# A conv and mixture-of-experts block: expert work over sorted tokens in blocks, in place of every expert over every token

## The chip, the cores and the metric

The program runs on one core of one Trainium2 chip. The metric is the device time of one execution in microseconds (us); lower is better. The engines are named as in the profile: PE is the matmul engine (TensorE; PEld its weight loads), DVE the vector engine, ACT the scalar engine, POOL the GpSimd engine, and SP the engine that only issues transfers. Every engine works off its own instruction list strictly in order and waits on semaphores.

## The reference, cut to what matters

```python
# x: (4, 256, 64, 64) float32
x = x + deform_conv(ln_over_channels(x))      # 9 taps, each sample bilinear from 4 corners, weight 256x256 per tap
t = tokens(x)                                 # 16384 tokens of 256
z = layernorm(t)
logits = z @ router_w.T                       # 8 experts
rw, re = top_k(softmax(logits), 2); rw = rw / sum(rw)
out = z
for e in range(8):
    h = gelu(z @ w1[e] + b1[e])               # 256 -> 256
    out = out + combine[:, e:e+1] * (h @ w2[e] + b2[e])
result = t + out
```

Each token has non-zero weights `combine` for two of the eight experts only.

## The kernel before, in words

The 16384 tokens are cut into 32 groups of 512 (four tiles of 128 tokens). The kernel is a software pipeline over iterations i; in an iteration several stages work, each on another group: A (load x, normalise over channels, make rows), T (write the rows into a patch table in DRAM), P (offset convolution, sample positions and weights), B (gather, blend and convolve), M (router and experts) and O (the last expert products of the group and the output). The lags are in L59: B runs from i = 8 to 39, M from 9 to 40, O from 10 to 41.

An iteration has 18 steps j, one for each pair of samples (36 samples per group: 4 tiles by 9 taps). The order in which each engine takes its parts is written out by hand, by step.

- **Gather and blend.** POOL issues one indirect gather per sample (L424), 128 rows of 4 KB from the patch table, into a ring of six buffers; a gather waits until the sample six places before it is blended. ACT multiplies the first corner (L453), DVE adds the other three (L598, six instructions per pair). POOL also computes four reciprocal roots per group (L388, L390), each of which waits for DVE to finish a tile (L613 to L619) and stands in POOL's order between two gathers.
- **Convolution.** PE transposes the pair (L872). ACT rounds the result to `fp32r` (L460), DVE takes the remainder (L608), and PE multiplies in three `fp32r` products, high by high, high by low and low by high (L897): 36 samples x 2 channel halves x 3 = 216 matmuls of 256 columns per group. It adds x in the same bank (L890) and DVE finishes the tile.
- **Experts.** Stage M transposes the normalised group z (L965), splits it likewise into `fp32r` parts, computes the logits (L974, L976) and the two best experts on DVE with an exponential on ACT (L484). Then every expert works on all 512 tokens: 96 `fp32r` matmuls of 512 columns (L908), 16 gelu instructions of 512 columns on ACT (L466), 64 plain float32 matmuls of 256 columns (L919), and 32 DVE instructions that add a tile's result times its weight (L635). Sixteen of the 18 steps carry one such first product and two tiles of a second one.
- **Output.** Stage O transposes the sum (L991), adds the second bias (L994), and SP stores it (L354).
- **Start.** In iterations 1 and 2 the weights are loaded through staging buffers and split into high and low parts by ACT (L559) and DVE (L843). L1012 is the offset convolution, plain float32 with 512 columns.

```python
for cc in range(CC):
    for n, (x, w) in enumerate(PARTS):        # PARTS = ((0, 0), (0, 1), (1, 0))
        ins = nc.tensor.matmul(dst, sampT[x][:, j % TRING, h, cc], convw[w][:, k, cc],
                               start=False, stop=(k == TAPS - 1 and cc == CC - 1 and n == 2), ...)
```

## Time and profile before

| | |
|---|---|
| time before, median of 3 runs | 3256.8 us (3249.12 to 3257.75) |
| the profiled execution's own time | 3251.36 us |
| its span, first to last instruction | 3249.5 us |
| mean granted PE clock | 0.987 of 2.4 GHz |
| busy share | PE 96%, PEld 84%, DVE 85%, ACT 47%, POOL 44% |
| chain of waits that ended last | PE 75%, DMA 10%, DVE 6%, issue 3% |
| memory traffic | 708.19 MB, 218 GB/s |

Busy time of an engine is the time covered by its instructions; instructions of one engine can overlap, so the sum of single durations can exceed it. One matmul of plain float32 leaves two records, one of `fp32r` or a transpose leaves one. "Idle before" is the engine's idle time just ahead of a group of instructions, with what released it.

### The profile page before, as it was taken

The page shows a single profiled execution, that of the slowest core. Times are in us where ns is not written, and L with a number is a line of the kernel's source. Part 1 is how long each engine was busy: PE and PEld are TensorE (multiplying, and loading weights), DVE is VectorE, ACT ScalarE, POOL GpSimd, SP SyncE. Part 2 cuts the span into 40 slices and gives each one's busy share as a digit, 9 for nine tenths or more (in the row PEclk, how much of TensorE's full clock was granted, in tenths as well). Part 3 has the DMA queues.
Part 4 walks back from the last instruction along what each step waited for, and adds up shares of the span by engine and source line. Part 5 has one row for each costly group of instructions (what it writes and reads, how often), then busy time and mean ns, then how long its engine had stood idle before and what let it go on. Part 6 is the DMA issues. An engine that isn't in the chain of part 4 may idle for free.

```text
span 3249.5 us, 60154 instructions
## 1 busy us (share of the span) xinstructions
PE 3113.1 (96%) x18880; PEld 2728.9 (84%) x18880; DVE 2774.1 (85%) x7667; ACT 1512.2 (47%) x2902; POOL 1414.4 (44%) x1547
## 2 busy tenths in 40 slices
PE   3669999999999999999999999999999999999999
PEld 2358888888888898888888888888888899888987
DVE  3688988988898888898888898898888898888883
ACT  2344444444444454454444444444444444444442
POOL 1254444444444444445444445444444444444540
PEclk8789999999999999999999999999999999999999
DMA  7776666666666766666766666666666666666660
GB/s 226 242 268 205 221 220 227 227 230 212 219 224 220 240 232 213 229 213 226 236 221 217 228 215 226 231 227 227 211 211 222 207 214 233 220 212 218 230 205 14
DMA packets 226580, 708.19 MB, mean 218 GB/s; under 512 B 26624, under 2 KB 59800, under 8 KB 226140
## 3 DMA queue, kind: packets, MB, share of 16 engines
q0 software_dynamic: 165888, 604.05, 55.2%
q1 hardware_dynamic: 60380, 100.30, 9.5%
q8 instruction: 156, 2.56, 0.3%
q14 instruction: 156, 1.28, 0.1%
HBM read 644.75 MB, written 59.51 MB: 217 GB/s over the span
## 4 chain that ended last, share of the span: by engine, by line
PE 75%; DMA 10%; DVE 6%; issue 3%; SPq 1%; ACT 1%; POOL 1%; DVEq 0%; POOLq 0%; ACTq 0%
PE ps_y L919 22%; PE ps_conv L897 19%; PE ps_h L908 19%; DMA patch<-patch_table,idx 8%; PE ps_t L872 6%; PE ps_m L1012 4%; DVE samp L598 4%; DMA patch_table<-xn 2%; PE ps_m L991 1%; PE ps_m L976 1%; PE ps_m L974 1%; PE ps_conv L890 1%; ACT samp L453 1%; DVE acc L635 1%; PE ps_m L1034 1%
## 5 line engine op out<-in xcount | busy, mean ns | idle before, releaser
L598 DVE SCALAR_TENSOR_TENSOR samp<-patch,w_dve,samp 128x256 f32<-128x256 f32 x3456 | 1472.8, 479 | 143.1 <-ACT samp L453 139.4
L424 POOL DMA_INDIRECT patch<-patch_table,idx x1152 | 1227.3, 1065 | 829.1 <-DVE samp L598 549.3
L919 PE MATMUL ps_y<-w2s,hT 128*128 128x256 f32 x4096 | 968.5, 380 | 0.9 <-DVE acc L635 0.6
L919 PEld LDWEIGHTS ps_y<-w2s,hT 128*128 128x128 f32 x4096 | 772.7, 190 | 122.9 <-issue 4.5
L897 PE MATMUL ps_conv<-convw_hi,sampT_hi 128*128 128x256 f32 x2304 | 734.0, 319 | 0.0
L453 ACT ACTIVATE samp<-patch,w_act 128x256 f32<-128x256 f32 x1152 | 542.7, 504 | 307.4 <-DMA patch<-patch_table,idx 304.8
L460 ACT CAST sampT_hi<-ps_t 128x512 fp32r<-128x512 f32 x576 | 335.2, 582 | 710.4 <-PE ps_t L872 710.1
L897 PE MATMUL ps_conv<-convw_hi,sampT_lo 128*128 128x256 f32 x2304 | 650.0, 282 | 0.0
L897 PE MATMUL ps_conv<-convw_lo,sampT_hi 128*128 128x256 f32 x2304 | 649.4, 282 | 0.0
L635 DVE SCALAR_TENSOR_TENSOR acc<-ps_y,comb,acc 128x256 f32<-128x256 f32 x1024 | 462.7, 479 | 129.7 <-PE ps_y L919 125.2
L466 ACT ACTIVATE hT<-ps_h,b1s 128x512 f32<-128x512 f32 x512 | 351.8, 687 | 367.6 <-PE ps_h L908 343.2
L897 PEld LDWEIGHTS ps_conv<-convw_hi,sampT_hi 128*128 128x128 f32 x2304 | 438.2, 190 | 20.6 <-issue 13.8
L897 PEld LDWEIGHTS ps_conv<-convw_lo,sampT_hi 128*128 128x128 f32 x2304 | 438.2, 190 | 20.3 <-issue 12.4
L908 PE MATMUL ps_h<-zT_hi,w_hi 128*128 128x512 f32 x1024 | 450.2, 440 | 0.2
L608 DVE TENSOR_TENSOR sampT_lo<-ps_t,sampT_hi 128x512 fp32r<-128x512 f32 x576 | 394.5, 685 | 57.8 <-ACT sampT_hi L460 55.7
L897 PEld LDWEIGHTS ps_conv<-convw_hi,sampT_lo 128*128 128x128 f32 x2304 | 436.4, 189 | 0.0
L872 PE MATMUL ps_t<-ident,samp 128*128 128x128 f32 x2304 | 350.8, 275 | 62.3 <-DVE samp L598 62.0
L908 PE MATMUL ps_h<-zT_lo,w_hi 128*128 128x512 f32 x1024 | 405.3, 396 | 0.0
L908 PE MATMUL ps_h<-zT_hi,w_lo 128*128 128x512 f32 x1024 | 404.3, 395 | 0.0
L388 POOL TENSOR_SCALAR ve_b<-mv_b 128x1 f32<-128x1 f32 x128 | 32.8, 256 | 790.3 <-DVE mv_b L619 790.3
L872 PEld LDWEIGHTS ps_t<-ident,samp 128*128 128x128 f32 x2304 | 265.4, 141 | 73.4 <-DVE samp L598 59.3
L908 PEld LDWEIGHTS ps_h<-zT_lo,w_hi 128*128 128x128 f32 x1024 | 192.9, 188 | 46.2
(128 smaller groups left out, 2556.9 us busy)
## 6 DMA issues: line engine op xcount, KB each, us to landing
patch_table<-xn SPq DMA_DIRECT2D x128, 256.0 KB, 5.2
patch<-patch_table,idx POOLq DMA_INDIRECT x1152, 5.5
xa<-xg SPq DMA_DIRECT2D x32, 512.0 KB, 5.5
xb<-xg SPq DMA_DIRECT2D x32, 512.0 KB, 4.1
out<-xa SPq DMA_DIRECT2D x32, 512.0 KB, 5.2
patch_table<-patch SPq DMA_DIRECT2D x6, 1430.0 KB
patch<-conv_w SPq DMA_DIRECT2D x9, 256.0 KB, 4.1
patch<-w SPq DMA_DIRECT2D x8, 256.0 KB, 5.7
```

What stands on the lines that cost most here:

```text
L424: nc.gpsimd.indirect_dma_start(patch[:, s % GRING], None, table, bass.IndirectOffsetOnAxis(idx[s // PAIRS][:, s % PAIRS:s % PAIRS + 1], 0) ...
L453: nc.scalar.activation(samp[:, s % SRING], patch[:, s % GRING, 0:C], ACT.Copy, scale=w_act[:, s:s + 1]).then_inc(s_first, 1)
L460: nc.scalar.copy(sampT[0][:, j % TRING], ps_t[j % 2][:]).then_inc(s_sampT, 1)
L466: nc.scalar.activation(hT[:, e % 2, fc], ps_h[:], ACT.Gelu, bias=b1s[:, e, fc:fc + 1]).then_inc(s_g, 1)
L598: ins = nc.vector.scalar_tensor_tensor(samp[:, s % SRING], src, w_dve[:, c - 1, s:s + 1], samp[:, s % SRING], ALU.mult, ALU.add)
L608: nc.vector.tensor_tensor(sampT[1][:, j % TRING], ps_t[j % 2][:], sampT[0][:, j % TRING].bitcast(F32), ALU.subtract).then_inc(s_low, 1)
L635: nc.vector.scalar_tensor_tensor(acc[:, t], ps_y[use % 2][:, 0:C], comb[:, t, e:e + 1], acc[:, t], ALU.mult, ALU.add).then_inc(s_acc, 1)
L872: ins = nc.tensor.transpose(ps_t[j % 2][:, h, cc], samp[:, (2 * j + h) % SRING, cc * PT:(cc + 1) * PT], ident[:])
L897: ins = nc.tensor.matmul(dst, sampT[x][:, j % TRING, h, cc], convw[w][:, k, cc], start=False, stop=(k == TAPS - 1 and cc == CC - 1 and n = ...
L908: ins = nc.tensor.matmul(ps_h[:], w1s[w][:, e, cc, fc * PT:(fc + 1) * PT], zT[x][:, cc], start=(cc == 0 and n == 0), stop=(cc == CC - 1 an ...
L919: ins = nc.tensor.matmul(ps_y[use % 2][:, 0:C], hT[:, e % 2, fc, t * PT:(t + 1) * PT], w2s[:, e, fc], start=(fc == 0), stop=(fc == CC - 1))
L1012: ins = nc.tensor.matmul(ps_m[0:96], offw[:, cc, ky].rearrange("p x o -> p (x o)"), src, start=(n == 0), stop=(n == 5))
```

## The change

**Products.** The `fp32r` parts go: the convolution, the router and both expert products become plain float32 matmuls. The convolution has 72 of them per group. The remainders on DVE and the staging of split weights go too.

**Experts on their own tokens.** The 32 groups are taken in ten chunks (3, 4, 4, 4, 4, 4, 3, 2, 2, 2 groups). For each group DVE finds the two best experts, PE counts the tokens' ranks within each expert (products with a triangular and an all-ones matrix), and DVE computes a row number for each token and choice. The share of the two experts comes from one tanh of the gap between the two best logits; the exponential goes. POOL scatters the four tiles of z twice to rows of a DRAM tensor `z_rows` (eight indirect writes of 128 rows of 1 KB). When a chunk is complete, DVE lists its blocks (128 rows of one expert each; a chunk of n groups always has 8n + 7 of them, 326 in all, a fixed number that covers the worst split), POOL writes zero rows behind the last token of each expert (eight indirect writes), and the blocks run, one begun per step and none in every third step while stage B is active.

For a block, SP reads its row number into a register and fetches it (128 KB), PE transposes it (2), ACT reads the expert's number into a register and copies that expert's first weights (128x512) and the transposed block (128x256); PE does four float32 matmuls of 128 columns; ACT reads the number again and does two gelu instructions of 128 columns; PE reads the number into a register and does two float32 matmuls of 256 columns; ACT copies the result (128x256), SP stores it (128 KB) to a DRAM tensor.

When a chunk's blocks are stored, its groups are joined, one per iteration: iterations 16 to 18 and 21 to 49. POOL gathers the two results of each tile (eight indirect reads), SP loads z + x of the group, which stage M had stored to DRAM (512 KB each way), DVE adds the eight products with the shares, and the output goes as before, in steps 10 to 17. Six more iterations (44 to 49) than the blocks need only join.

```diff
+CHUNKS = (3, 4, 4, 4, 4, 4, 3, 2, 2, 2)
+BLOCKS = [SLOTS * n + E - 1 for n in CHUNKS]
...
+        ready = (FIRST[c] + n - 1 + LAG_M + 1) * PAIRS + 6
+        for _ in range(BLOCKS[c]):
+            step = max(step + 1, ready)
+            while step // PAIRS < last_b and step % 3 == 2:
+                step += 1
+            begins.append(step)
+        done = (step + 9) // PAIRS + 1
+        for _ in range(n):
+            joins.append(max(done, joins[-1] + 1 if joins else 0))
...
+BEGINS, JOINS = plan()
+HIDDEN, RESULT, STORED = 2, 4, 5
+FETCH = 3
...
+                def fetch_block(b):
+                    c = chunk_of_block(b)
+                    sp.wait_ge(s_blk, c + 1)
...
+                    sp.wait_ge(s_zin_t, count(b - ZRING + 1))
+                    row = sp.value_load(block_z[0:1, b:b + 1], min_val=0, max_val=sum(REGION) - PT)
+                    sp.dma_start(zin[:, b % ZRING], z_rows[bass.ds(row, PT), :]).then_inc(s_zin[b % ZRING], 16)
...
+                def spread(k):
+                    pool.wait_ge(s_slot, m + 1)
+                    pool.wait_ge(s_z, TILES * m + TILES)
+                    choice, t = k // TILES, k % TILES
+                    nc.gpsimd.indirect_dma_start(
+                        z_rows, bass.IndirectOffsetOnAxis(slot[:, m, choice, t:t + 1], 0),
+                        z[:, m % 2, t], None).then_inc(s_scat[m % 2], 16)
...
+                    if s < ZROWS // ZDMAS and chunk_over:
+                        fill_ends(s)
+                    if 4 <= s < 4 + 2 * SLOTS and s % 2 == 0 and on["O"]:
+                        collect((s - 4) // 2)
...
+                    if 27 <= s < 27 + SLOTS and on["M"]:
+                        spread(s - 27)
...
+                def take_block(b):
+                    e = expert_of(b)
+                    act.wait_ge(s_h, count(b - WRING + 1))
+                    nc.scalar.copy(w1e[:, b % WRING].unsqueeze(1), w1s[:, bass.ds(e, 1)]).then_inc(s_w1e, 1)
+                    act.wait_ge(s_zin_t, b + 1)
+                    nc.scalar.copy(zinT[:, b % WRING], ps_f[:, 0]).then_inc(s_zinT, 1)
+
+                def hidden_block(b):
+                    e = expert_of(b)
+                    act.wait_ge(s_h, b + 1)
+                    act.wait_ge(s_y, count(b - HRING + 1))
+                    for fc in range(CC):
+                        ins = nc.scalar.activation(hT[:, b % HRING, fc], ps_f[:, 1, fc], ACT.Gelu,
+                                                   bias=b1s[:, bass.ds(e, 1), fc])
+                    ins.then_inc(s_g, 1)
...
-                def low_parts(j):
...
-                            for n, (x, w) in enumerate(PARTS):
-                                ins = nc.tensor.matmul(dst, sampT[x][:, j % TRING, h, cc], convw[w][:, k, cc],
...
+                            ins = nc.tensor.matmul(dst, sampT[:, j % TRING, h, cc], convw[:, k, cc],
...
+                def take_block(b):
+                    pe.wait_ge(s_zin[b % ZRING], 16 * (b // ZRING) + 16)
+                    pe.wait_ge(s_zinT, b)
+                    pe.wait_ge(s_g, begun(BEGINS[b] - HIDDEN + 1))
...
+                def hidden_block(b):
+                    pe.wait_ge(s_zinT, begun(BEGINS[b] + HIDDEN))
+                    pe.wait_ge(s_w1e, b + 1)
+                    pe.wait_ge(s_g, b)
...
+                def result_block(b):
+                    pe.wait_ge(s_blk, chunk_of_block(b) + 1)
+                    e = pe.value_load(block_e[0:1, b:b + 1], min_val=0, max_val=E - 1)
+                    pe.wait_ge(s_g, b + 1)
+                    pe.wait_ge(s_yout, b)
...
+                def mix_tile(t):
+                    o = JOINS.index(i)
+                    if t == 0:
+                        dve.wait_ge(s_sum_in, 16 * (o + 1))
+                    dve.wait_ge(s_ygot[t], 16 * TOP * (o + 1))
+                    nc.vector.scalar_tensor_tensor(acc[:, t], ygot[:, 0, t], share[:, o, 0, t:t + 1], acc[:, t],
+                                                   ALU.mult, ALU.add).then_inc(s_half, 1)
...
```

On each engine a step takes its parts in this order: PE transposes the sample pair, then the result of the block begun four steps earlier, the hidden product of the one begun two steps earlier, the parts of the other stages, the convolution of the pair before, and last the transposes of the block that begins. ACT takes the first corner of the next pair, rounds off the transposed pair, then result, gelu and the two copies of the beginning block.

## Rows read from the trace of the kernel before

**Rows 1.** The page: busy time of each engine, and the chain that ended last.

```profile
PE 3113.1 (96%) x18880; PEld 2728.9 (84%) x18880; DVE 2774.1 (85%) x7667; ACT 1512.2 (47%) x2902; POOL 1414.4 (44%) x1547
...
PE 75%; DMA 10%; DVE 6%; issue 3%; SPq 1%; ACT 1%; POOL 1%; DVEq 0%; POOLq 0%; ACTq 0%
```

**Rows 2.** Stretches: PE, PEld, DVE, ACT, POOL busy, granted clock, DMA share, GB/s.

```profile
50.00:100.00 50.00, 24.70 (x84) 13.32 (x84) 24.55 (x103) 15.18 (x35) 3.78 (x6) 0.74 0.84 229
...
1000.00:1100.00 100.00, 100.00 (x619) 88.36 (x618) 89.93 (x250) 48.98 (x95) 46.82 (x53) 1.00 0.64 217
```

**Rows 3.** One line of DVE, one instruction per group: ns, first and last start.

```profile
L800 DVE TENSOR_TENSOR acc<-x,z x32: 1224/1226/1227, 252.1 to 3197.3; 128x1024 f32<-128x1024 f32 x32
```

**Rows 4.** Timeline of PE in one step: start us, length us, line, instructions.

```profile
1507.26 0.28 PE L897 MATMUL ps_conv<-convw_lo,sampT_hi 128*128 128x256 f32 x1
...
1507.38 0.28 PE L897 MATMUL ps_conv<-convw_hi,sampT_lo 128*128 128x256 f32 x1
...
1508.21 0.60 PE L872 MATMUL ps_t<-ident,samp 128*128 128x128 f32 x4
...
1508.56 0.48 PE L908 MATMUL ps_h<-zT_hi,w_hi 128*128 128x512 f32 x1
...
1510.04 1.89 PE L919 MATMUL ps_y<-w2s,hT 128*128 128x256 f32 x8
...
1511.76 2.74 PE L1012 MATMUL ps_m<-chan,offw 128*96 128x512 f32 x6
```

**Rows 5.** Costliest groups by line: count, busy us, mean ns, idle before.

```profile
L598 DVE SCALAR_TENSOR_TENSOR samp<-patch,w_dve,samp 128x256 f32<-128x256 f32 x3456 | 1472.8, 479 | 143.1 <-ACT samp L453 139.4 <-issue 0.2
...
L424 POOL DMA_INDIRECT patch<-patch_table,idx x1152 | 1227.3, 1065 | 829.1 <-DVE samp L598 549.3 <-issue 267.0 <-DMA patch_table<-xn 6.5
...
L453 ACT ACTIVATE samp<-patch,w_act 128x256 f32<-128x256 f32 x1152 | 542.7, 504 | 307.4 <-DMA patch<-patch_table,idx 304.8 <-issue 1.1
...
L635 DVE SCALAR_TENSOR_TENSOR acc<-ps_y,comb,acc 128x256 f32<-128x256 f32 x1024 | 462.7, 479 | 129.7 <-PE ps_y L919 125.2
...
L608 DVE TENSOR_TENSOR sampT_lo<-ps_t,sampT_hi 128x512 fp32r<-128x512 f32 x576 | 394.5, 685 | 57.8 <-ACT sampT_hi L460 55.7
...
L460 ACT CAST sampT_hi<-ps_t 128x512 fp32r<-128x512 f32 x576 | 335.2, 582 | 710.4 <-PE ps_t L872 710.1
...
L466 ACT ACTIVATE hT<-ps_h,b1s 128x512 f32<-128x512 f32 x512 | 351.8, 687 | 367.6 <-PE ps_h L908 343.2 <-ACT w_act L474 23.1
```

**Rows 6.** Timeline of POOL: two consecutive gathers, and the first one of all.

```profile
1563.47 0.95 POOL L424 DMA_INDIRECT patch<-patch_table,idx  x1 [0.30 <-issue]
...
1564.72 0.94 POOL L424 DMA_INDIRECT patch<-patch_table,idx  x1 [0.30 <-issue]
...
134.84 1.21 POOL L424 DMA_INDIRECT patch<-patch_table,idx  x1 [8.36 <-issue]
```

**Rows 7.** The gathers of L424, from issue to landing.

```profile
DMA to landing us min/median/max: 3.9/5.5/8.4
```

**Rows 8.** Who waited for whom: us in total, times, longest.

```profile
POOL ve_b L388 <- DVE mv_b L619: 790.3, 128, 14.9
...
DVE samp L598 <- ACT samp L453: 139.4, 206, 4.3
...
SPq L354 <- ACT xa L521: 1490.1, 32, 78.3
```

**Rows 9.** Timeline of DVE: step 4 of iterations 8 and 9, start of 40.

```profile
158.50 0.19 DVE L764 COPY w_dve<-w_ring 128x54 f32<-128x54 f32 x1
...
236.71 0.19 DVE L764 COPY w_dve<-w_ring 128x54 f32<-128x54 f32 x1
...
3171.68 0.69 DVE L608 TENSOR_TENSOR sampT_lo<-ps_t,sampT_hi 128x512 fp32r<-128x512 f32 x1 [1.66 <-ACT sampT_hi L460]
```

**Rows 10.** DMA queues: packets, MB, share of 16 engines' span.

```profile
q0 software_dynamic: 165888, 604.05, 55.2%
...
q1 hardware_dynamic: 60380, 100.30, 9.5%
```

More of the change, by code:

```diff
@@ new lines, with constant_columns @@
+NBLOCKS = sum(BLOCKS)
+MOST = max(CHUNKS)
+KMOST, BMOST = TILES * MOST, max(BLOCKS)
+ZPART = PT // E
+ZROWS = PT // ZPART
+ZDMAS = ENT // C
+ZRING, WRING, HRING, YRING = 4, 3, 3, 3
+def constant_columns():
+    widths = (("tri", PT), ("ones", PT), ("eidx", TILES * E), ("low", E * E), ("k128", KMOST),
+              ("tix", BMOST), ("own", E), ("zoff", ZROWS // ZDMAS))
+    at, out = 0, {}
+    for name, width in widths:
+        out[name] = (at, at + width)
+        at += width
+    return out, at
@@ new lines, in build @@
+        place = sb("place", [PT, E])
+        placed = sb("placed", [PT, E])
+        zrow = sb("zrow", [PT, 1])
+        zidx = sb("zidx", [PT, ZROWS // ZDMAS], I32)
+        more = sb("more", [PT, E, KMOST])
+        blocks = sb("blocks", [PT, E])
+        upto = sb("upto", [PT, E, E])
+        ends = sb("ends", [PT, E])
+        starts = sb("starts", [PT, E])
+        shift = sb("shift", [PT, E])
+        shifts = sb("shifts", [PT, MOST, TOP, TILES, E])
+        shift_f = sb("shift_f", [PT, MOST, TOP, TILES])
@@ L212, in build @@
         s_y = sem("s_y")
[L213 removed]
+        s_yout = sem("s_yout")
+        s_ystore = [sem(f"s_ystore{i}") for i in range(YRING)]
+        s_ygot = [sem(f"s_ygot{i}") for i in range(TILES)]
+        s_half = sem("s_half")
+        s_mix = sem("s_mix")
+        s_ct_t = sem("s_ct_t")
+        s_ct = sem("s_ct")
         s_o_t = sem("s_o_t")
@@ new lines, in iterate, with block_at, chunk_of_block, joined_before @@
+        def iterate(body):
+            for i in range(last):
+                body(i, active(i))
+        begins_at = {step: b for b, step in enumerate(BEGINS)}
+        def block_at(i, j, phase):
+            return begins_at.get(i * PAIRS + j - phase)
+        def chunk_of_block(b):
+            return max(c for c in range(len(CHUNKS)) if BLOCK0[c] <= b)
+        def joined_before(i):
+            return sum(at < i for at in JOINS)
+        def begun(step):
+            return sum(at < step for at in BEGINS)
@@ L274, in count, with ranked_by, ends_chunk, stores_in @@
+        def ranked_by(i):
+            return min(max(i - LAG_M + 1, 0), groups)
+        def ends_chunk(m):
+            return m + 1 in FIRST
+        def stores_in(ring, b):
+            return len(range(ring, b + 1, YRING))
         def count(value):
-            return max(value, 0) if isinstance(value, int) else value
+            return max(value, 0)
         def tile_of(s):
```

828 lines of the change are left out of this document (456 added, 372 removed).

## Prediction

> **What bounds it now.** I read the page first: PE is busy 96% of the span and makes up 75% of the chain that ended last, DVE is next at 85%, ACT and POOL are under half [rows 1]. The stretches say that this holds all through the middle: PE 100 of 100 us at full clock, DVE 90, DMA engines at 0.64 of their time [rows 2]. The distance between the first and last group's L800, divided by 31, is the price of a group: (3197.3 - 252.1) / 31 = 95.0 us [rows 3]. The kernel is thus 135 us up to the first gather [rows 6], 32 x 95.0 = 3040 (rounding included), and 78 us from iteration 40 to the end (3249.5 - 3171.7) [rows 9].
>
> **What a product costs.** The starts in the timeline of PE, not the lengths, are the prices [rows 4]. `fp32r`, 256 columns: one each 0.119 us. `fp32r`, 512 columns: six in 1508.56 to 1510.04, 0.247 each. Plain float32, 256 columns: eight records (four matmuls) in 1510.04 to 1511.76, so 0.43 per matmul. A transpose: four in 0.35, 0.088 each. So three `fp32r` products cost 0.357 and the one plain product that replaces them 0.43: this half of the change is a loss on PE.
>
> **PE per group.** Now: convolution 216 x 0.119 = 25.7; first expert products 96 x 0.247 = 23.7; second 64 x 0.43 = 27.5; the remaining 18 of 95 is everything else. After: convolution 72 x 0.43 = 31.0. A block is 2 transposes (0.18), four plain matmuls of 128 columns and two of 256 (0.86). No row has a plain matmul of 128 columns; its two records take at least two transposes' 0.176 and at most the 0.43 of 256 columns. I take 0.24, two records at the 0.119 spacing that goes with a weight load. A block is then 2.0 us, and 326 / 32 = 10.2 blocks make 20.4 per group. The rest is 18 plus about 1.5 (the bias product is plain now, and ranks are counted). Sum 71 us, against 95. The saving is real, but 24 us is what PE could give, not what the kernel gets.
>
> **DVE per group.** 2774.1 busy now [rows 1]. Out go the remainders, 394.5 (L608), and the expert sums, 462.7 (L635) [rows 5], and about 75 of small remainders. In come eight additions per join (256 x 0.45 = 116) and about 60 for the block lists, ten times some 20 short instructions. That leaves 2020, 63 per group. DVE is no longer near the bound.
>
> **ACT per group.** 47 now (1512.2 / 32) [rows 1]. Gelu at 512 columns goes (11.0) and with the exponential two table loads (about 2.6). A block adds: weights copy 0.58 as L460, three pieces of 256 columns (transposed block, result, gelu in two halves) at 0.50 to 0.69 as L453 and L466 [rows 5]: 2.2 us, 22 per group. Sum 56 without the register reads.
>
> **Register reads.** Two on ACT, one on PE and one on SP per block, each in front of the work that needs it. No row shows one. The lower bound is nothing, since the read can run while the instruction ahead of it executes; the upper is the 0.94 us that POOL takes over 128 indices [rows 6]. I take 0.3 exposed, nearest to the 0.30 that a sequencer needs between two gathers [rows 6]: 6 us on ACT (62) and 3 on PE (74). SP has the room: it now waits 1490 us for L354 alone [rows 8], and fetches three steps ahead.
>
> The Trainium skill (Runtime: NRT & Kernel Launch, Instruction fetch mechanics) gives about 200 ns per register loaded from HBM; by that the reads would be hidden on ACT, and the sum would be some 100 us less.
>
> **POOL and the gather loop: the next bound.** In iteration 8 PE has no expert work yet, and still step 4 of iteration 8 to step 4 of iteration 9 takes 236.71 - 158.50 = 78.2 us [rows 9]. That is the loop of the six-buffer ring: a pair is blended, POOL issues the next gathers 1.25 apart [rows 6], they land 5.5 after issue (3.9 to 8.4) [rows 7], ACT takes 0.50, DVE six pieces [rows 5]; and four times a group POOL stands waiting for DVE to finish a tile, 790.3 / 128 = 6.2 us each [rows 8]. Today this loop hides below PE's 95.
>
> Into this loop the change puts eight scatters (behind the wait of sample 27, between the last nine gathers) and eight result gathers (between samples 4 and 18), all in POOL's order. Each is an indirect transfer of 128 rows; I price it as a gather, (1227.3 + 267.0) / 1152 = 1.30 us with its gap [rows 5]. POOL's own work becomes 52 x 1.30 + 6 = 74 us. Ends of the range: all of it fills POOL's waits, and the group stays at 78 (or falls to 75, since DVE's 0.69 per pair for L608 leaves the loop); or all of it adds, 78 + 16 x 1.30 = 99. Walked through: from the wait of sample 27 to sample 33 twelve indirect transfers (15.6 us) stand where six (7.8) stood, and the blend of step 16 comes about 5 us later; in steps 2 to 8, 20 of them and the tile's root (28.5 us) stand against about 26 that the loop needs, which costs some 3 once landings are added. PE in steps 2 to 10 has six blocks, both offset convolutions, logits and transposes, about 43 us where the loop would take 40: 3 more. With 1 us for dearer landings that is 90 us for an iteration with blocks, scatters and a join.
>
> There are 22 such iterations (16 to 18, 21 to 39). Iterations 12 to 15, 19 and 20 have no join: 84. Iterations 8 to 11 have no blocks: 80.
>
> **The end.** From iteration 40 the blocks of the last two chunks still run, 18 + 18 + 15 steps. There a step is a chain: hidden product 0.96, gelu 0.7, weights copy 0.58, block copy 0.5, the read 0.3, and four handovers, 3.6 us; 51 steps are 184. Then seven joins, each waiting for the one before to free its buffer: load 4 (the lower end of a gather's landing), eight additions 3.8, transposes, bias and two copies some 4, so 12: 84. With the last store 270 us, against 78 today. Scattered rows and chunks are paid for here.
>
> **The start.** The first gather waits for eight chained groups, not for the weight split; 135 stays.
>
> **DMA.** Added: scatters, result gathers, block fetches and stores of 1 KB rows, 152 MB; z + x out and back 34; zero rows 21. 207 MB at the gathers' rate (604.05 MB in 55.2% of the span [rows 10]) is 614 us of 16 engines; by packets at the other queue's rate (60380 in 9.5%) some 168,000 are 860. With today's 2125 that is 2740 to 2990, 85 to 93% of the span. It doesn't end the chain, but landings lengthen.
>
> **Sum.** 135 + 4 x 80 + 6 x 84 + 22 x 90 + 270 = 3209 us of span, 3211 as time, against 3251.4 of the profiled execution. The median of the runs is 5 us above that execution: 3216, 1.2% faster. A difference under 0.3% can't be told from none here.
>
> **Rivals.**
> - **The loop swallows it** (0.18): scatters and result gathers fill POOL's waits, a group costs 80 or less in all. For it: POOL idles 25 of 78 us in iteration 8. Against: both stand exactly where gathers are late. 135 + 4 x 78 + 28 x 80 + 250 = 2937; say 2945.
> - **ACT becomes the bound** (0.20), the slower side. Place: the register read ahead of the gelu and the one ahead of the weights copy. If both are exposed at 0.94, a step with a block costs ACT 1.6 for the pair, 2.2 + 0.3 + 1.9 for the block, two of three steps, and 0.5 of other work: 97 us a group, and 4.6 a step at the end. 135 + 320 + 28 x 97 + 300 = 3470. It decides from about 0.6 us exposed per read, where a group passes 90. ACT also ends a step only after PE's last transposes of it, so it has no lead to spend.
> - **The clock** (0.10). While PE was busy 24.7 of 50 us its mean granted clock was 0.74 [rows 2]. With 71 to 74 us of work in 90, a clock of 0.8 brings PE itself to 92, and near 0.74 to 100: 3550. The Trainium skill (TensorE: Matmul & The Clock Gate, HAM oscillation) has an engine that waits on data between bursts fall back to 1.2 GHz. Against: the gaps are spread over every step.
> - **DMA** (0.10). At 93% share landings go from 5.5 to the 8.4 seen at worst; two or three exposed ones in each half of a group add 7: 28 x 7 more, 3400.
> - That the change doesn't do what it says is no case of weight: 326 blocks are fixed by the chunks, whatever the tokens choose.
>
> **Chances and range.** The forecast's own case has 0.42, between 3100 and 3310, as a group costs 87 to 93. Faster: the loop's 0.18, and most of the forecast's (0.29), and a little of the others, 0.49. Same: 0.07. Slower: 0.44. Cases of both signs are that close because break-even is a group at 91.3. The range goes from the first rival to the second, 2960 to 3480.
>
> **What would show it.** Right: L598's waits for the gathers far above today's 139 us [rows 8] as DVE falls to about 62%; PE at 75 to 80% busy; POOL 65%; groups 88 to 92 us apart with joins and near 80 before block one; 270 us behind the last convolution. Wrong: convolution matmuls not 0.43 apart; a scatter's record much longer or shorter than 0.94; ACT idle ahead of gelu or copies by "issue" of about a microsecond; a mean clock under 0.95 in the middle; groups evenly under 82.

## The result, and the profile after

The changed kernel takes 3501.1 us (median of 4 runs, 3495.0 to 3505.4) against 3253.7 us before (4 runs, 3249.1 to 3257.8): a ratio of 1.0762, 95% interval 1.0738 to 1.0786. It is 7.6% slower, where 1.2% faster was forecast, and 21 us above the end of the forecast's range.

The page of the changed kernel: busy time of each engine, the clock by slice, the DMA queues, the chain that ended last.

```profile
PE 2732.9 (78%) x14164; PEld 2135.0 (61%) x14164; DVE 2091.7 (60%) x6501; ACT 1662.6 (48%) x3937; POOL 1947.6 (56%) x2097
PEclk8898889998999989998999989998999999999975
...
q0 software_dynamic: 193664, 681.68, 58.4%
q1 hardware_dynamic: 163596, 219.56, 18.4%
...
PE 26%; DMA 24%; DVE 15%; issue 12%; POOL 7%; ACT 3%; ACTq 1%; SPq 1%; POOLq 0%; DVEq 0%
```

PE fell from 96% to 78%, DVE from 85% to 60% [rows 1], and nothing took their place: no engine is near full, and the chain that ended last goes from hand to hand. The span of this execution is 3496.3 us. It falls apart into three pieces, of which the second ends where DVE starts to blend its last pair of samples. In DVE's timelines, before and after, that is:

```profile
3165.77 2.46 DVE L598 SCALAR_TENSOR_TENSOR samp<-patch,w_dve,samp 128x256 f32<-128x256 f32 x6
...
3172.89 2.07 DVE L764 SCALAR_TENSOR_TENSOR samp<-patch,w_dve,samp 128x256 f32<-128x256 f32 x5 [1.81 <-ACT samp L609]
```

The first gather is issued at 137.5 us (134.8 before). From there to the last blend it takes 3035 us, 3031 before. From the last blend to the end it takes 323 us, 84 before. (The forecast's 78 [rows 9] is counted from a later instruction.) Nearly the whole loss against the kernel before, 240 of 247 us of span, lies in the end. The forecast had the groups over at 135 + 320 + 504 + 1980 = 2939 us and the end at 270: against it the groups end 234 us late and the end is 53 longer.

Windows of the changed kernel (columns as in [rows 2]; the third is a stretch in which blocks run, the fourth block steps behind the last gather, the fifth late joins, the sixth nearly all groups together).

```profile
50.00:100.00 50.00, 20.80 (x75) 11.81 (x76) 15.46 (x72) 10.26 (x22) 2.53 (x4) 0.67 0.86 253
350.00:450.00 100.00, 69.31 (x312) 53.80 (x312) 69.46 (x223) 36.84 (x79) 59.33 (x63) 0.85 0.72 241
1000.00:1100.00 100.00, 88.94 (x486) 70.89 (x484) 65.78 (x201) 57.40 (x139) 61.05 (x67) 0.97 0.83 288
3245.00:3365.00 120.00, 80.69 (x455) 63.15 (x455) 7.23 (x16) 60.23 (x159) 16.83 (x18) 0.99 0.33 103
3380.00:3490.00 110.00, 46.68 (x105) 18.51 (x106) 23.56 (x53) 11.05 (x19) 45.81 (x48) 0.50 0.36 115
...
500.00:3100.00 2600.00, 2165.88 (x11530) 1723.42 (x11529) 1692.77 (x5223) 1337.39 (x3199) 1580.89 (x1699) 0.94 0.82 278
```

At 350 us there are no blocks yet: PE is busy 69 of 100 us, DMA share 0.72, and a group still takes 90 us, where the forecast had 80. So it was not only block work that made groups long. The price of a group is again read from one DVE instruction per group, z + x (for [rows 3]):

```profile
L1024 DVE TENSOR_TENSOR s_sum<-x,z x32: 1206/1210/1219, 247.4 to 3204.2; 128x1024 f32<-128x1024 f32 x32
```

The starts are 95.4 us apart in the mean. One by one: 88 to 92 in the first three (scatters, no or few blocks), 91 to 95 with blocks, 94.6 to 98.8 in most with a join, and three of 106.2, 102.6 and 107.3 at the image boundaries.

Who waited for whom (us in total, times, longest; for [rows 8]), and the gathers with the new transfers of POOL (for [rows 5]):

```profile
DVE samp L764 <- ACT samp L609: 910.5, 529, 12.4
ACT samp L609 <- DMA patch<-patch_table,idx: 824.0, 544, 8.5
POOL ve_b L498 <- DVE mv_b L778: 404.1, 122, 11.0
POOL patch L574 <- DMA patch_table<-xn: 31.8, 7, 10.7
...
L574 POOL DMA_INDIRECT patch<-patch_table,idx x1152 | 1192.1, 1035 | 652.2 <-issue 333.9 <-DVE samp L764 173.2 <-DMA y_rows<-yout 76.4
L525 POOL DMA_INDIRECT z_rows<-z,slot x256 | 271.9, 1062 | 102.4 <-issue 68.3 <-DVE slot L860 27.6 <-DVE samp L764 6.4
L545 POOL DMA_INDIRECT ygot<-y_rows,yslot x256 | 256.5, 1002 | 229.4 <-DVE acc L931 154.2 <-issue 71.6 <-DMA y_rows<-yout 1.8
```

DVE waits 910 us for the first corner (139 before) and ACT 824 us for gathers (305 before [rows 5]). Gathers land 5.9 us after issue (5.5 before [rows 7]), so they are issued late far more than they are slow. POOL's timeline shows why, in the last half of a group without blocks:

```profile
354.66 0.23 POOL L498 TENSOR_SCALAR ve_b<-mv_b 128x1 f32<-128x1 f32 x1 [2.64 <-DVE mv_b L778]
354.97 0.57 POOL L500 TENSOR_TENSOR rs_b<-ve_b,minus_half 128x1 f32<-128x1 f32 x1
355.74 1.11 POOL L525 DMA_INDIRECT z_rows<-z,slot  x1 [0.20 <-issue]
357.15 1.10 POOL L574 DMA_INDIRECT patch<-patch_table,idx  x1 [0.31 <-issue]
358.55 1.01 POOL L525 DMA_INDIRECT z_rows<-z,slot  x1 [0.30 <-issue]
...
374.49 1.19 POOL L525 DMA_INDIRECT z_rows<-z,slot  x1 [0.31 <-issue]
375.98 0.95 POOL L574 DMA_INDIRECT patch<-patch_table,idx  x1 [0.30 <-issue]
383.69 0.26 POOL L498 TENSOR_SCALAR ve_b<-mv_b 128x1 f32<-128x1 f32 x1 [6.76 <-DVE mv_b L778]
384.04 0.57 POOL L500 TENSOR_TENSOR rs_b<-ve_b,minus_half 128x1 f32<-128x1 f32 x1
384.85 1.07 POOL L574 DMA_INDIRECT patch<-patch_table,idx  x1 [0.25 <-DMA patch_table<-xn]
```

From 355.74 to 375.98 scatters (L525) and gathers (L574) alternate, one pair of them in 2.7 us, with no more than 0.3 us between two: eight samples in 20 us where eight gathers alone take 10. And when the gather of the last sample is out at 376.9, POOL stands 6.76 us at the root (L498) of a tile that DVE finishes in step 16, while buffers are free (the samples whose buffers the next group's first gathers take were blended at 373.3) and those gathers could go.

### The profile page after: what moved, and what is told of

Read it like the earlier page. It is cut to its first block, busy times and chain, and to the rows that moved or that the text cites. A ratio compares the mean times of both kernels' runs of the same rounds, so it can differ in the third digit from the quotient of the medians.

```text
span 3496.3 us, 57766 instructions
## 1 busy us (share of the span) xinstructions
PE 2732.9 (78%) x14164; PEld 2135.0 (61%) x14164; DVE 2091.7 (60%) x6501; ACT 1662.6 (48%) x3937; POOL 1947.6 (56%) x2097
## 4 chain that ended last, share of the span: by engine, by line
PE 26%; DMA 24%; DVE 15%; issue 12%; POOL 7%; ACT 3%; ACTq 1%; SPq 1%; POOLq 0%; DVEq 0%
DMA patch<-patch_table,idx 22%; DVE samp L764 11%; PE ps_conv L1082 6%; PE ps_y L1111 5%; PE ps_f L1101 4%; PE ps_m L1166 3%; POOL patch L574 3%; PE ps_t L1058 3%; POOL z_rows L525 3%; ACT samp L609 2%; PE ps_n L1215 1%; PE ps_n L1151 1%; PE ps_f L1092 1%; DMA y_rows<-yout 1%; DMA patch_table<-xn 1%
## 5 line engine op out<-in xcount | busy, mean ns | idle before, releaser
L574 POOL DMA_INDIRECT patch<-patch_table,idx x1152 | 1192.1, 1035 | 652.2 <-issue 333.9
L1082 PE MATMUL ps_conv<-convw,sampT 128*128 128x256 f32 x4608 | 1163.4, 397 | 0.0
L1082 PEld LDWEIGHTS ps_conv<-convw,sampT 128*128 128x128 f32 x4608 | 878.7, 201 | 167.0 <-issue 57.1
L616 ACT COPY sampT<-ps_t 128x512 f32<-128x512 f32 x576 | 331.1, 575 | 260.4 <-PE ps_t L1058 259.1
L1111 PE MATMUL ps_y<-w2s,hT 128*128 x1304 | 390.3, 425 | 67.3 <-issue 64.4
L545 POOL DMA_INDIRECT ygot<-y_rows,yslot x256 | 256.5, 1002 | 229.4 <-DVE acc L931 154.2
L1101 PE MATMUL ps_f<-zinT,w1e 128*128 128x128 f32 x2608 | 357.2, 282 | 1.0 <-ACT zinT L635 0.8
L1101 PEld LDWEIGHTS ps_f<-zinT,w1e 128*128 128x128 f32 x2608 | 345.1, 198 | 14.9 <-ACT zinT L635 2.9
L525 POOL DMA_INDIRECT z_rows<-z,slot x256 | 271.9, 1062 | 102.4 <-issue 68.3
L1111 PEld LDWEIGHTS ps_y<-w2s,hT 128*128 128x128 f32 x1304 | 235.5, 201 | 147.5 <-issue 125.0
L642 ACT ACTIVATE hT<-ps_f,b1s 128x128 f32<-128x128 f32 x652 | 204.5, 365 | 142.1 <-PE ps_f L1101 132.4
L498 POOL TENSOR_SCALAR ve_b<-mv_b 128x1 f32<-128x1 f32 x128 | 32.4, 253 | 404.5 <-DVE mv_b L778 404.1
L649 ACT COPY yout<-ps_y 128x256 f32<-128x256 f32 x326 | 122.2, 375 | 102.1 <-PE ps_y L1111 98.8
```

What stands on the lines that cost most here:

```text
L525: nc.gpsimd.indirect_dma_start(z_rows, bass.IndirectOffsetOnAxis(slot[:, m, choice, t:t + 1], 0), z[:, m % 2, t], None).then_inc(s_scat[m ...
L545: nc.gpsimd.indirect_dma_start(ygot[:, choice, t], None, y_rows[c], bass.IndirectOffsetOnAxis(yslot[:, o, choice, t:t + 1], 0)).then_inc(s ...
L574: nc.gpsimd.indirect_dma_start(patch[:, s % GRING], None, table, bass.IndirectOffsetOnAxis(idx[s // PAIRS][:, s % PAIRS:s % PAIRS + 1], 0) ...
L616: nc.scalar.copy(sampT[:, j % TRING], ps_t[j % 2][:]).then_inc(s_sampT, 1)
L642: ins = nc.scalar.activation(hT[:, b % HRING, fc], ps_f[:, 1, fc], ACT.Gelu, bias=b1s[:, bass.ds(e, 1), fc])
L1082: ins = nc.tensor.matmul(dst, sampT[:, j % TRING, h, cc], convw[:, k, cc], start=False, stop=(k == TAPS - 1 and cc == CC - 1), skip_group_ ...
```

## The experiments

Each variant was run once, but for the last two with all changes, which were run four times. The changed kernel's own four runs lie 10 us apart, and the kernel before took 3253 to 3267 us beside the different variants, so differences below some 15 us decide nothing. The last blend is its start as in the timeline above, and the end is the span less that. All measured values, in us:

```
run                      time     last blend   end
changed kernel           3501.1   3172.9       323
ring9                    3489.2   3165.4       322
rootpos                  3395.3   3066.3       327
spspread                 3334.5   3010.7       322
nocollect                3467.5   3149.4       316
tmove                    3492.6   3169.6       321
late_tables              3460.9   3137.6       321
ring9_roots              3271.6   2946.7       323
six_roots_spreads        3337.6   3008.3       328
ring9_roots_spreads      3236.9   2910.9       323
corner_ahead             3275.8   2944.0       330
fixed_experts            3445.4   3156.9       287
end_joins                3433.1   3187.4       243
all_moved                3151.6   2904.7       244
all_moved_late_tables    3124.5   2879.3       243
products_only            3393.5   3306.6        85
```

**Nine buffers alone** (ring9).

```diff
-GRING = 6
+GRING = 9
-ZRING, WRING, HRING, YRING = 4, 3, 3, 3
+ZRING, WRING, HRING, YRING = 4, 2, 2, 3
```

For the space, the transposed z, z + x and the output also share one buffer here, which adds waits on ACT and DVE; all runs with nine buffers have them.

> The changed kernel with nine gather buffers in place of six (space made by two buffers instead of three for the weights copy, the transposed block and the gelu result, and one buffer shared by the transposed z, z + x and the output). Theory A: a group's 90 to 96 us are the loop of the gather ring with POOL's order of 52 indirect transfers and its root waits; nine buffers hide most of it, groups fall to 82 to 88 and the time to 3200 to 3330. Theory B: the DMA engines or ACT set the pace: groups stay within 1 us of 95 and the time at 3480 to 3510. The end behind the last gather stays at about 325 us by both.

It took 3489.2 us, which is theory B by its number. The waits of POOL in this kernel say otherwise:

```profile
POOL ve_b L498 <- DVE mv_b L781: 624.4, 125, 11.5
```

POOL's wait at the roots grew from 404 to 624 us: what three more buffers allow was given back there, since a root stands at a fixed sample of POOL's order. Whether that is the cause was left to the runs with the roots moved.

**The roots moved, six buffers** (rootpos). The third tile's root and normalisation go into the next iteration.

```diff
+                    if s == 3 and on["M"]:
+                        rsqrt_tile(2, m)
+                    if s == 9 and on["M"]:
+                        rsqrt_tile(TILES - 1, m)
                     if s == 7:
-                        if on["M"]:
-                            rsqrt_tile(TILES - 1, m)
...
-                    if s in (21, 27, 35):
-                        rsqrt_tile((21, 27, 35).index(s), g)
+                    if s in (23, 29):
+                        rsqrt_tile((23, 29).index(s), g)
```

> Still six gather buffers; POOL takes the four root computations per group two to four gathers later (after samples 23, 29, and 3 and 9 of the next group), so that none of them keeps back a gather whose buffer is free. Theory A: the wait of POOL for DVE's finished tiles is a part of the loop: groups get 3 to 6 us shorter, time 3320 to 3410. Theory B: POOL waits there only for what it would wait for anyway (a buffer): within 15 us of 3501.

3395.3 us, in theory A's range: 106 us for four root computations a group put two to four samples later, with one normalisation of DVE. The first three groups fell from 88 to 92 us to 79 to 81, with the scatters in their old place. POOL's wait at the roots, 404 us before, is all but gone:

```profile
POOL ve_b L498 <- DVE mv_b L781: 16.1, 2, 12.0
```

**The scatters off POOL** (spspread). Left out: the sorting itself, a block no longer holds its expert's tokens.

```diff
-                    if 27 <= s < 27 + SLOTS and on["M"]:
-                        spread(s - 27)
...
+                        for k in range(SLOTS):
+                            ...
+                            sp.dma_start(z_rows[row:row + PT], z[:, m % 2, t]).then_inc(s_scat[m % 2], 16)
```

> The eight scatters of z per group leave POOL's order: SP writes the same 128 rows of 1 KB each to fixed rows of the same tensor with plain transfers, and blocks fetch those rows (the block's expert no longer matches its tokens; the number of blocks, bytes and instructions stays). Theory A, POOL's order: each scatter stands in it with its full 1.3 us, the part of a group from DVE's step 11 to step 16 falls from 29.5 to about 20, groups from 95 to 85, time about 3210 to 3260. Theory B, DMA load: the bytes are the same, so groups stay at 93 to 96 and the time at 3470 to 3510.

3334.5 us. The part of a group between the finished tiles of DVE's steps 11 and 16 fell from 29.6 to 18.3 us without blocks and from 27 to 22 with them, groups by 5 on the average. The first three groups fell to 79 to 85 us, about as far as with the roots moved. With the bytes of the scatters unchanged it is POOL's order; the gain is 167 us and not the 240 to 290 of theory A. The roots stayed where they were, and POOL still waited 418 us at them.

**The result gathers left out** (nocollect; the joins add zeros for the experts).

```diff
-                    if 4 <= s < 4 + 2 * SLOTS and s % 2 == 0 and on["O"]:
-                        collect((s - 4) // 2)
```

> The result gathers are left out (eight indirect reads per join; the joins add zeros instead of the experts' results). Theory A, POOL's order: they cost their 1.3 us only where gathers are late, so less than the scatters: groups with joins fall from 95.5 by 3 to 5 us (to the 91 to 93 of the groups before the first join), and each of the joins at the end loses about 8 us (17.4 to about 10); time 3330 to 3400. Theory B: they fill waits in the loop, groups stay at 95, only the end gains some 60 us: 3430 to 3450.

3467.5 us: 24 us of the 34 in the groups (1 us per join) and 7 in the end. Both theories missed. In the loop the result gathers, between samples 4 and 18, were nearly hidden, and a late join hardly waits for them (16.3 us from one to the next in place of 17.4).

**Both together** (ring9_roots), **then the scatters moved too** (ring9_roots_spreads), **and that with six buffers** (six_roots_spreads).

```diff
-                    if 27 <= s < 27 + SLOTS and on["M"]:
-                        spread(s - 27)
+                    if s >= 32 and on["M"]:
+                        spread(s - 32)
...
+                    if s < 4 and 0 < m <= groups:
+                        spread(4 + s, m - 1)
```

> Nine gather buffers and the four root computations moved behind samples 24, 30, and 4 and 10 of the next group. Nine buffers alone gave 3489, moved roots alone with six buffers 3395. Theory A: the roots' places had tied POOL to DVE, so that more buffers could not be used; both together give more than the sum: 3300 to 3370. Theory B: what is left is a chain between ACT, PE and DVE (a step's last block copy on ACT stands ahead of the first corner two steps on): 3375 to 3395, groups with joins at 92 to 94.

> As ring9_roots, and the eight scatters of a group stand behind samples 32 to 35 and 0 to 3 of the next group (the zero fills behind 4 to 7) in place of 27 to 34. Theory A: at sample 27 POOL waits for the row numbers (DVE's step 12 or 13), which takes the whole lead of the gathers away once per group; moved, POOL's 111.7 us of waiting for the row numbers go and the time is 60 to 130 us below ring9_roots. Theory B, POOL's time: eight more transfers cost the same wherever they stand, within 20 us of ring9_roots.

> Six gather buffers, with both moves of POOL's order: roots behind samples 23, 29, and 3 and 9 of the next group (3395 alone), scatters behind 32 to 35 and 0 to 3, fills behind 4 to 7. Theory A, order first: POOL waits 111.7 us for the row numbers at sample 27, the move gives 40 to 80 us also with six buffers, time 3315 to 3355. Theory B: with six buffers there is no lead that the scatters could use, each stands in the loop with its 1.3 us wherever it is: 3375 to 3400, and it is the three more buffers that pay.

In ring9_roots the roots stand behind samples 24, 30, 4 and 10, one later than in rootpos. It took 3271.6 us, below both ranges: nine buffers gave 12 us with the old order, no more than the noise, and 124 with the new one. The scatters moved on top gave 35, between what the two theories had; with six buffers they gave 58 (3395.3 to 3337.6), as theory A had it. What POOL waited for once the roots were moved were the row numbers of the first scatter. In rootpos, from the waits of POOL:

```profile
POOL z_rows L525 <- DVE slot L863: 111.7, 30, 26.1
```

In ring9_roots:

```profile
POOL z_rows L525 <- DVE slot L866: 146.7, 31, 26.0
```

And in six_roots_spreads:

```profile
POOL z_rows L525 <- DVE slot L868: 28.1, 1, 28.1
```

All but one of these waits are gone. So order alone is worth 164 us with six buffers, and the buffers 101 more once the order lets them be used (3337.6 to 3236.9).

**The table writes** (tmove, then late_tables). SP writes the normalised group in step 12 of its own iteration.

```diff
-                    if on["T"]:
-                        d = i - LAG_T
...
+                    if j == 12 and on["A"]:
+                        write_table(i)
```

In late_tables this holds from iteration 8 on (`LAG_B <= i < groups`), and before that the old place.

> SP writes a group's rows into the patch table in step 12 of the iteration that normalises them, in place of the first step of the next one. Theory A: at the three image boundaries the gathers of the next image wait for table writes that SP issues late because it stands in its blocks' waits (iterations of 106.2, 102.6 and 107.3 us against 95 to 96); the three become 95 to 97 and the time 3465 to 3480. Rival: those iterations are long for another reason, within 5 us of 3501.

> The changed kernel with the table writes in step 12 of the group's own iteration only from iteration 8 on; in iterations 0 to 7 they stay where they were. With the writes moved in all iterations the three boundaries lost most of their 10 us each (POOL's wait for table writes went from 31.8 to 8.2 us), but the first tile was finished 19 us later (192.9 against 173.6) and the time fell by 9 only. Theory: the start lost it, because the next load of x stood behind the wait for the normalised group; then the first tile is at 173 to 176 again and the time 3465 to 3477. Rival: the start has another cause or the boundaries' time was not on the path, 3488 or more.

tmove: 3492.6 us, 9 less, within the noise, where 21 to 36 were expected. The boundaries did lose their time (periods of 100.5, 98.8 and 96.8 in place of 106.2, 102.6 and 107.3), and the start took it: the first tile of the first group was finished at 192.9 us in place of 173.6. late_tables: 171.9, and 3460.9 us. It gave 40 us, 4 more than the most expected; 23 of them lie in the three boundary groups (98.4, 97.8, 96.8), the rest in small differences elsewhere that these single runs can't assign. The wait at one such boundary in the changed kernel, in POOL's timeline, and what SP did before:

```profile
1625.47 1.06 POOL L574 DMA_INDIRECT patch<-patch_table,idx  x1 [10.68 <-DMA patch_table<-xn]
...
1604.24 0.34 SPq L468 DMA_DIRECT2D xb<-xg  x1
1616.79 0.34 SPq L472 DMA_DIRECT2D out<-outT  x1
1617.17 0.43 SPq L393 DMA_DIRECT2D xa<-xg  x1
1617.65 3.98 SPq L407 DMA_DIRECT2D patch_table<-xn  x4
```

The expectation has SP standing in its blocks' waits. At this boundary and the third it is another transfer: SP stands at the output store of a join, the last one of the iteration, until ACT has copied the output, and the table writes come behind it.

**The first corner two steps ahead** (corner_ahead: ACT multiplies the pair j + 2 in place of j + 1, on top of ring9_roots_spreads and tmove).

```diff
-                    if on["B"] and j + 1 < PAIRS:
-                        first_corner(j + 1)
+                    if on["B"] and j + 2 < PAIRS:
+                        first_corner(j + 2, g)
+                    elif on["B"] and i + 1 < groups + LAG_B:
+                        first_corner(j + 2 - PAIRS, g + 1)
```

> As ring9_roots_spreads with the table writes of tmove, and ACT multiplies the first corner of the pair two steps ahead in place of one. Theory B (the chain: blend, transpose, the step's block work on PE, the block's copy on ACT, first corner, blend of two steps on): broken here, groups with blocks and joins fall from 90 or more to 80 to 86, time 3080 to 3200. If the order on ACT does not matter, the time is that of ring9_roots_spreads less the 20 to 35 us of the table writes.

3275.8 us, 39 more than ring9_roots_spreads and outside both expectations. About 21 of the 39 are the later start that the table writes of tmove bring (first tile finished at 189.4 in place of 168.7). DVE's wait for the first corner fell from 549 to 251 us, so that wait was broken up, and it did not pay: ACT now stood in its order at gathers that had not landed (265 us in ring9_roots_spreads), with the copies of the transposed pairs behind them:

```profile
ACT samp L618 <- DMA patch<-patch_table,idx: 709.9, 440, 6.7
```

**Without register reads on PE and ACT** (fixed_experts: a block's expert is its number modulo eight, not its tokens').

```diff
-                    return act.value_load(block_e[0:1, b:b + 1], min_val=0, max_val=E - 1)
+                    return b % E
...
-                    e = pe.value_load(block_e[0:1, b:b + 1], min_val=0, max_val=E - 1)
+                    e = b % E
```

> The changed kernel without the register reads on PE and ACT (the expert of a block is its number modulo eight instead of the one of its tokens; SP's read of the row stays). Theory A: the reads matter only where blocks are a chain: 47 steps behind the last gather lose 0.3 to 0.7 us each, and groups lose up to 1 us, time 3440 to 3480. Theory B: they cost nothing even there, within 5 us of 3501. Theory C (the prediction's rival, ACT bound by reads): groups fall by 5 us or more, time under 3340.

3445.4 us: theory A. Of the 56 us the end lost 37, 0.8 for each of 47 block steps, the groups 16 (0.5 each, near the noise). A block step of the end, PE in the changed kernel:

```profile
3289.22 1.13 PE L1111 MATMUL ps_y<-w2s,hT 128*128 x4 [0.49 <-issue]
3290.19 1.05 PE L1101 MATMUL ps_f<-zinT,w1e 128*128 128x128 f32 x8
3292.15 0.41 PE L1092 MATMUL ps_f<-ident,zin 128*128 128x128 f32 x2 [0.90 <-ACT hT L642]
3293.20 1.13 PE L1111 MATMUL ps_y<-w2s,hT 128*128 x4 [0.65 <-issue]
```

and in fixed_experts:

```profile
3281.82 1.03 PE L1111 MATMUL ps_y<-w2s,hT 128*128 128x256 f32 x4
3282.68 1.05 PE L1101 MATMUL ps_f<-zinT,w1e 128*128 128x128 f32 x8
3284.60 0.41 PE L1092 MATMUL ps_f<-ident,zin 128*128 128x128 f32 x2 [0.86 <-ACT hT L642]
3284.84 1.03 PE L1111 MATMUL ps_y<-w2s,hT 128*128 128x256 f32 x4
```

Steps are 3.98 us apart here (3.8 to 4.0) against 3.02. The "issue" of 0.49 and 0.65 us ahead of L1111 is PE's read, exposed, and it is gone in the second. On ACT the same stretch has 0.35 ahead of most weights copies, and no "issue" ahead of the gelus: there the read hides behind the wait for PE.

**The late joins** (end_joins). Nine joins start four steps apart from iteration 41 on; every second one uses the free gather buffers.

```diff
+            START[o] = max(TAIL0 * PAIRS, START.get(o - 1, 0) + GAP, stored)
...
+        late_acc = patch[:, 0].rearrange("p (t c) -> p t c", t=TILES)
+        late_ygot = patch[:, 1:3].rearrange("p k (t c) -> p k t c", t=TILES)
```

> The changed kernel with the nine joins from iteration 41 on started four steps apart, from the first step of iteration 41, alternating between the join's buffers and the gather buffers that are free by then; the joins before iteration 41 stay. Theory: a late join costs 17.4 us because its result gathers, load, additions, products and copies follow each other through one set of buffers. Then seven joins leave the end, two stay behind the last block with a latency of some 15 us each, and the 326 us behind the last gather become 230 to 260: time 3405 to 3435. Rival: POOL's or the DMA's own time (8 x 1.3 us and 1.5 MB a join) sets the pace, then the end gets at most 45 us shorter: 3455 or more.

3433.1 us, the end 243 in place of 323, in the range expected; the groups took 14 more, about the noise. A late join of the changed kernel, first PE's timeline:

```profile
3416.94 1.08 PE L1212 MATMUL ps_n<-ident,acc 128*128 128x128 f32 x4 [8.66 <-issue]
3417.95 2.07 PE L1215 MATMUL ps_n<-combT,b2s 8*128 8x512 f32 x2
3420.85 1.08 PE L1212 MATMUL ps_n<-ident,acc 128*128 128x128 f32 x4 [0.82 <-ACT outT L728]
3421.86 2.07 PE L1215 MATMUL ps_n<-combT,b2s 8*128 8x512 f32 x2
3434.39 1.08 PE L1212 MATMUL ps_n<-ident,acc 128*128 128x128 f32 x4 [8.62 <-issue]
```

and DVE's first addition of the next one:

```profile
3430.53 0.48 DVE L928 SCALAR_TENSOR_TENSOR acc<-ygot,share,acc 128x256 f32<-128x256 f32 x1 [13.69 <-DMA acc<-s_rows]
```

From 3416.94 to 3434.39 is one period, 17.4 us: two rounds of transposes and bias product at half clock with their copies (7.8, to 3424.7), the load of z + x that may start only now (issued at 3425.1, 5.4 until DVE goes on at 3430.5), eight additions (3.8), and 0.4 of handovers. The result gathers run beside it. With two sets of buffers and joins that start between block steps, this chain leaves the end.

**All of it** (all_moved; all_moved_late_tables with the table writes of late_tables): the changes of ring9_roots_spreads, of the table writes and of end_joins in one kernel.

> ring9_roots_spreads (3237), with the table writes of tmove and the joins of end_joins. Expected: the three image boundaries give back 10 to 19 us each, 20 to 40 in all, and the end 65 to 95 us: 3100 to 3150, that is 3 to 5% faster than the kernel before. If the end is bound by something else, 3190 to 3210.

> all_moved (3152) with the table writes of late_tables. By the theory of the start, the first tile is finished some 19 us earlier and nothing else changes: 3125 to 3142. If the start has another cause, 3145 to 3155.

all_moved takes 3151.6 us (4 runs), 2 us above the range expected, a ratio to the kernel before of 0.9651 (0.9610 to 0.9691). all_moved_late_tables takes 3124.5 us (4 runs, 3123.8 to 3139.3), a ratio of 0.9616 (0.9586 to 0.9646): 3.8% faster than the kernel before, and 377 us below the changed kernel with the same products, the same blocks and the same bytes. Its steady stretches:

```profile
1000.00:1100.00 100.00, 89.00 (x498) 72.37 (x498) 70.11 (x228) 56.68 (x141) 60.25 (x63) 0.97 0.84 285
1700.00:1800.00 100.00, 89.16 (x515) 72.61 (x516) 71.81 (x226) 58.94 (x146) 67.84 (x72) 1.00 0.87 304
```

PE is busy 89 of 100 us and groups with a join are 82 to 92 us apart. What holds them there is not settled: by its busy time in these stretches PE's own work in a group is about 80 us (89% of 90), so little is left to wait for.

**The products alone** (products_only: the kernel before with a plain float32 convolution; experts as before).

```diff
-                            for n, (x, w) in enumerate(PARTS):
-                                ins = nc.tensor.matmul(dst, sampT[x][:, j % TRING, h, cc], convw[w][:, k, cc],
+                            ins = nc.tensor.matmul(dst, sampT[0][:, j % TRING, h, cc], convw[0][:, k, cc],
```

> The kernel before, with the convolution alone in plain float32 (72 matmuls per group instead of 216 fp32r ones; DVE's 576 remainders go); experts, router and output as before. By the starts in the trace before, a plain matmul of 256 columns is 0.43 us and three fp32r ones 0.357: 5.3 us more per group on PE, 170 us in all, time 3400 to 3430. Rival: the loop lost DVE's 0.69 us per pair, and PE was not the whole bound: 3240 to 3330.

3393.5 us, 7 below the range: 126 us more than the kernel before beside these runs (3267.1), 140 more than its median above (3253.7), so some 4 a group. Most groups there are 101.5 us apart against 96 to 96.5 before, which is the 5.3 forecast; the last nine lose 2 to 5. The loss on PE is real while PE is the bound. No run has the sorted experts with the `fp32r` products, so what this half costs in the changed kernel is not shown; PE idles there for 17% of the groups' time.

## Why the prediction was wrong

- **What bounds the kernel before, and the price of a product**: right. products_only gave 5.3 us in most groups, as forecast, and some 4 over all.
- **PE, DVE, ACT per group**: near for DVE. Forecast were 74, 63 and 62 us. From 500 to 3100 us the engines are busy 83, 65 and 51% of the time, for a group of 95.4 us 79, 62 and 49. ACT's 62 has 6 for register reads, which busy time leaves out. PE's surplus may lie in busy time, where a short burst that stands alone counts to the end of its last record (0.41 for two transposes that start 0.11 apart), and in the granted clock, 0.94 there; no run separates them. A block's products are as priced: eight records of 128 columns in 0.89 us (0.22 a matmul; 0.24 taken).
- **The next bound is the gather loop with POOL's order**: right in kind. This was the step where the forecast looked for the bound, and rootpos, spspread and ring9_roots show it.
- **The size of that loop**: the step that failed. "80, 84, 90" were 88 to 92, 91 to 95 and 94.6 to 98.8. Walking POOL, the eight scatters were said to cost 2 us in a group without blocks (80, and 78 without any scatter). With the roots where they stood, they cost 7 to 12 us there (88 to 92 against 79 to 85 in spspread), near their full 1.3 us each: from sample 27 on POOL issues without a gap, and behind sample 35 stands a root that waits for DVE's step 16. With the roots moved and the scatters kept, the same groups took 79 to 81, so it is the two together: the term that was put at 2 is the price of eight transfers ahead of a wait. Averaged over all groups the scatters cost 5 us. The result gathers, priced in the same walk, cost about 1 us a group. The walk had set POOL's work against the time that the loop needs, and had not counted how many gathers were out when POOL reached each of its waits. The bound that the prediction itself had, 78 + 16 x 1.30 = 99, was nearer than the value taken.
- **The image boundaries**: not in the forecast at all. SP's order was waved off with "SP has the room". It has the idle time, but it works in order, stands at a join's output store (at two of the three boundaries), and issues the table writes behind it: 31.8 us of POOL's waits in the changed kernel, 23 us at the boundaries by late_tables.
- **Register reads**: the 0.3 taken was near in size (0.35 on ACT, 0.46 to 0.65 on PE in the end), and so was 3.6 for a block step (3.8 to 4.0; 47 of them, the prediction counted 51). In the groups they cost some 0.5 us, where 6 on ACT and 3 on PE stood in the walk. The Trainium skill (Runtime: NRT & Kernel Launch, Instruction fetch mechanics) has about 200 ns per register loaded from HBM; these, from a tensor on the chip, were exposed for longer. The prediction drew from the figure that hidden reads on ACT would take some 100 us off the sum; taking away ACT's and PE's altogether took off 56.
- **The late joins**: 12 forecast, 17.4 measured. The chain was seen ("each waiting for the one before to free its buffer"), its load was taken at 4 and is 5.4, and PE's part at some 4 where it is 7.8: the products run at 1.2 GHz, granted clock 0.50 with PE busy 47 of 110 us, and the two records of a bias product (L1215) start 1.02 us apart, where at granted clock 0.99 it is 0.53. The Trainium skill (TensorE: Matmul & The Clock Gate, HAM oscillation) has this fall for an engine that waits between bursts, and the trace agrees. Seven joins make 38 of the 53 us missed in the end. The 184 us forecast for the block steps came out near by luck: the steps were longer and fewer.
- **The rivals**: the time lies above the rival "ACT becomes the bound" (3470) with another cause than its own: ACT is 48% busy, and without its reads and PE's the kernel takes 3445. DMA did not saturate: its share is 0.83 in a steady stretch and rose to 0.84 to 0.87, groups falling, when the order was mended. The clock is not settled. It is 0.97 where blocks run, but 0.90 to 0.91 in stretches of 200 us with few or none (700 to 900, 1500 to 1700), and 0.94 from 500 to 3100 us: under the 0.95 that the prediction had set as a sign against itself. With the same products and a mended order it is 0.97 (all_moved_late_tables, 500 to 2850 us), so in part it follows from the waits; what it adds to them no run separates.
- **A detail told wrong ahead of the prediction**: the zero fills are four per chunk, 40 in the trace, where eight were written and 21 MB counted; with them POOL's queue moved 77.6 MB more than before, of which scatters and result gathers are 67, so they move some 10.

## What to carry to other kernels

In a queue that issues transfers in order, a small instruction that waits for another engine sets how many transfers can be out: for each such wait write down the last sample issued and the one whose buffer is free when the wait ends, and move the wait before adding buffers (12 us without the move, within the noise, and 124 with it) or transfers to that queue. SP needs the same care, however idle it is. When work leaves the bounding engine, the gain is decided at the next bound and at the end of the program, where what the pipeline hid (here 47 block steps and seven joins, 240 us more) stands alone, in part at half clock.

## What the hardware showed that I had not expected

- An indirect write of 128 rows of 1 KB costs POOL the same as a gather of 128 rows of 4 KB: records of 1.06 against 1.04 us, and 0.30 to the next.
- A value read into a register shows as "issue" on PE ahead of the product that uses it, 0.46 to 0.65 us, longer than ACT's 0.35.
- Gathers landed in 5.9 us at 259 GB/s and in 6.5 us at the 290 GB/s (904.9 MB in 3122 us) of the fastest version: 0.6 us later under 12% more traffic.
